# Graph neural network, third layer: degree and adjacency applied to x first, then both projections into one bank

## The edit

x2 now goes as the stationary operand against a constant `graph` of 256 columns, whose first 128 columns are the diagonal matrix of the degrees and whose last 128 are the transposed adjacency, in plain fp32. The result is x2 transposed, once scaled by degree and once multiplied by the adjacency, in two banks; each is split into high and low parts. The products with Wi and Wj then add up in one PSUM bank, and one VectorE addition joins x2b. The product with `adj_t`, the tiles `mj`, one use of a bank, and one VectorE addition are gone. ORDER is new for every engine. The uses of the ring behind it are counted one lower throughout.

```diff
@@ -35,11 +35,11 @@
-    "pe": "BABBDBCADCDCBCDACABCBDADBDAACAABBAACAACDBCCDC",
-    "act": "BADCABDBCABCCAABDABABABDAADDBCDCAAAABBDAAACCACDCABCDB",
-    "dve": "DCAADADBBDDDBBDACACBCBACACCCADADBAADAAABABCBDBDCDCCBCBBD",
-    "pool": "ACBABDBCABADAABBC",
-    "sp": "BXCBDXD",
+    "pe": "BABBBDCABCDDCCACBADCBADDBAAAABDBDCACACAACCBC",
+    "act": "ABBDBCDABCACCABADBAAABBDAADDBDCAACDDAABBCAACACACABCDB",
+    "dve": "CDDAABDBADDBBDAACCBBAACCDDCCDCAAADABDAAAACBBBCBCCCDBBDB",
+    "pool": "ABCBADBDCABAAABBC",
+    "sp": "BBCXDDX",
...
@@ -285,8 +284,8 @@
         pt1 = sb("pt1", [P, T, HC * P], F32)
         o1 = rpair("o1", [P, C, G])
 
-        xt2 = sb("xt2", [P, 2, C, G], F32R)
-        mj = rpair("mj", [P, T, D])
+        xt2 = sb("xt2", [P, 2, C, T, 2, P], F32R)
+        graph = sb("graph", [P, 2, P], F32)
         xt3 = sb("xt3", [P, C, G], F32)
         h3 = sb("h3", [P, T, D3 + 2], F32)
         h3x = sb("h3_swapped", [P, D3], F32)
...
@@ -300,7 +299,7 @@
             return Banks(psum[:, i:i + 2, :], [sem(f"{name}_full{k}") for k in range(2)],
                          [sem(f"{name}_free{k}") for k in range(2)], uses)
 
-        RA, RB, RC, RD = ring("a", 0, 11), ring("b", 2, 9), ring("c", 4, 11), ring("d", 6, 10)
+        RA, RB, RC, RD = ring("a", 0, 11), ring("b", 2, 9), ring("c", 4, 11), ring("d", 6, 9)
 
 
 
...
@@ -748,29 +746,28 @@
             def last(g, first=False):
 
 
-                cols(RD, g, 0, xt2, xt2_hi)
-                yield
-                RD.arrived(act, g, 1)
-                sc_.activation(mj[0][:, :, :], RD.bank(1).rearrange("p (t n) -> p t n", t=T), ACT.Copy).then_inc(mj_hi, 1)
-                yield
+                for c in range(C):
+                    RD.arrived(act, g, c)
+                    sc_.activation(xt2[:, 0, c].rearrange("p t k n -> p (t k n)"), RD.bank(c), ACT.Copy).then_inc(xt2_hi, 1)
+                    yield
                 inverse_std(2 * g + 1, mv2, rs2, var2_ready, safe2, rstd2_ready)
                 yield
+                RD.arrived(act, g, 3)
+                RD.release(sc_.activation(xt3[:, :, :].rearrange("p c n -> p (c n)"), RD.bank(3), ACT.Copy), 3)
...
@@ -824,7 +821,8 @@
             setup.link(ve.tensor_tensor(tmpc[:, 2:3], tmpc[:, 0:1], tmpc[:, 1:2], ALU.mult))
             setup.link(ve.tensor_scalar(row_ok[:, :], tmpc[:, 2:3], 0.0, 1.0, ALU.mult, ALU.add))
             ve.tensor_scalar(degb_bc[:, :], degb_bc[:, :], deg[:, 0:1], None, ALU.mult).then_inc(set_dve, 1)
-            dve.wait_ge(set_dve, 13)
+            ve.tensor_scalar(graph[:, 0, :], ident32[:, :], deg[:, 0:1], None, ALU.mult).then_inc(set_dve, 1)
+            dve.wait_ge(set_dve, 14)
 
             ch_a = Chain(dve, a_chain, 4)
             ch_b = Chain(dve, b_chain, 10)
...
@@ -979,7 +977,8 @@
 
                 if not first:
                     dve.wait_ge(x2b_ready, g)
-                    RD.arrived(dve, g - 1, 0)
+                    for c in range(C):
+                        RD.arrived(dve, g - 1, c)
                 for b in range(2):
                     RC.arrived(dve, g, 4 + b)
                     ch.add(ve.tensor_reduce(smax[:, 0, 8 * b:8 * b + 8], RC.bank(4 + b).rearrange("p (m n) -> p m n", n=NODES),
...
@@ -1014,24 +1013,17 @@
 
                 ch = ch_d
                 ch.start(g)
-                cols_low(RD, g, 0, xt2, xt2_hi)
-                yield
-
-                dve.wait_ge(mj_hi, g + 1)
-                RD.release(ve.tensor_tensor(mj[1][:, :, :], RD.bank(1).rearrange("p (t n) -> p t n", t=T),
-                                           mj[0][:, :, :].bitcast(F32), ALU.subtract), 1)
-                yield
+                for c in range(C):
+                    dve.wait_ge(xt2_hi, C * g + c + 1)
+                    RD.release(ve.tensor_tensor(xt2[:, 1, c].rearrange("p t k n -> p (t k n)"), RD.bank(c),
+                                               xt2[:, 0, c].rearrange("p t k n -> p (t k n)").bitcast(F32), ALU.subtract), c)
+                    yield
 
                 dve.wait_ge(x2b_ready, g + 1)
                 RD.arrived(dve, g, 2)
-                RD.release(ve.scalar_tensor_tensor(y2, RD.bank(2).rearrange("p (t n) -> p t n", t=T), deg[:, 0:1], x2b,
-                                                   ALU.mult, ALU.add), 2)
+                RD.release(ve.tensor_tensor(y2, RD.bank(2).rearrange("p (t n) -> p t n", t=T), x2b, ALU.add), 2)
                 yield
                 RD.evacuated(dve, g, 2)
-                RD.arrived(dve, g, 3)
-                RD.release(ve.tensor_tensor(y2, RD.bank(3).rearrange("p (t n) -> p t n", t=T), y2, ALU.add), 3)
-                yield
-                RD.evacuated(dve, g, 3)
                 yield from moments(ch, y2, st2, mv2, held2, var2_ready)
                 dve.wait_ge(var2_ready, 2 * g + 1)
                 dve.wait_ge(rstd2_ready, 2 * g + 1)
...
@@ -1316,49 +1308,56 @@
             def last(g, first=False):
 
 
-                cols(RD, g, 0, x2, x2_ready)
-                yield
-                RD.evacuated(pe, g, 0)
-                rows(RD, g, 1, xt2, [wm[s][:, 1] for s in range(2)], D)
-                yield
-                rows(RD, g, 2, xt2, [wm[s][:, 0] for s in range(2)], D)
-                yield
-                RD.evacuated(pe, g, 1)
-                RD.acquire(pe, g, 3)
-                for s in range(2):
-                    last = te.matmul(RD.bank(3), adj_t[:, :], mj[s][:, :, :].rearrange("p t n -> p (t n)"), start=(s == 0), stop=(s == 1))
-                RD.filled(last, 3)
-                yield
-
-                cols(RD, g, 4, x3, x3_ready)
-                yield
-                RD.evacuated(pe, g, 4)
-                RD.acquire(pe, g, 5)
+                pe.wait_ge(x2_ready, g + 1)
+                for c in range(C):
+                    RD.acquire(pe, g, c)
+                    for t in range(T):
+                        last = te.matmul(RD.bank(c)[:, t * G:t * G + G], x2[:, t, c * P:c * P + P], graph[:, :, :].rearrange("p k n -> p (k n)"),
+                                         start=True, stop=True)
+                    RD.filled(last, c)
+                yield
+                for c in range(C):
+                    RD.evacuated(pe, g, c)
+                RD.acquire(pe, g, 2)
+                for t in range(T):
+                    for k in range(2):
+                        for c in range(C):
+                            last = mm3(RD.bank(2)[:, t * D:t * D + D], [xt2[:, s, c, t, k, :] for s in range(2)],
+                                       [wm[s][:, k, c, :] for s in range(2)], k == 0 and c == 0, k == 1 and c == C - 1)
+                    if t == 0:
+                        yield
+                RD.filled(last, 2)
+                yield
+
+                cols(RD, g, 3, x3, x3_ready)
+                yield
+                RD.evacuated(pe, g, 3)
+                RD.acquire(pe, g, 4)
                 for t in range(T):
                     for c in range(C):
-                        last = te.matmul(RD.bank(5)[:, t * (D3 + 2):(t + 1) * (D3 + 2)], xt3[:, c, t * P:t * P + P],
+                        last = te.matmul(RD.bank(4)[:, t * (D3 + 2):(t + 1) * (D3 + 2)], xt3[:, c, t * P:t * P + P],
                                          w3[:, c, :], start=(c == 0), stop=(c == C - 1))
-                RD.filled(last, 5)
-                yield
...
```

More of the change, by code:

```diff
@@ L160, in build_program @@
         ident32 = sb("ident32", [P, P], F32)
-        adj_t = sb("adj_t", [P, P], F32R)
         deg = sb("deg", [P, 1], F32)
@@ L368, in build_program @@
         o_hi = sem("o_hi")
-        mj_hi = sem("mj_hi")
         h3_swapped = sem("h3_swapped")
@@ L461, in last @@
             def last(g, first=False):
-                RD.evacuated(sp, g, 5)
+                RD.evacuated(sp, g, 4)
                 sp.dma_start(h3x[0:NODES], h3[NODES:P, 0, 0:D3]).then_inc(h3_swapped, 16)
@@ L490, in _ @@
             po.memset(same[:, :].bitcast(F32), 0.0).then_inc(pool_set, 1)
-            po.memset(adj_t[:, :].bitcast(F32), 0.0).then_inc(pool_set, 1)
+            po.memset(graph[:, :, :], 0.0).then_inc(pool_set, 1)
             pool.wait_ge(pool_set, 4)
@@ L504, in _ @@
             pool.wait_ge(const_loaded, 16 * 13)
-            pool.wait_ge(set_dve, 13)
+            pool.wait_ge(set_dve, 14)
             def heads(g, first=False):
@@ L569, in last @@
                 yield
-                RD.arrived(pool, g, 4)
+                RD.arrived(pool, g, 3)
                 po.tensor_tensor(x3[:, :, D3:D], h3[:, :, 0:D3], x3[:, :, D3:D], ALU.add).then_inc(half_ready, 1)
@@ L594, in _ @@
             act.wait_ge(pool_set, 10)
-            act.wait_ge(set_dve, 13)
+            act.wait_ge(set_dve, 14)
             def positive(g, ring, u, e, f, done):
@@ L748, in last @@
             def last(g, first=False):
-                cols(RD, g, 0, xt2, xt2_hi)
-                yield
-                RD.arrived(act, g, 1)
```

(56 more changed lines are left out.)

## The program it belongs to

```python
x = _layernorm(x + L0(x, adj, ...))   # graph attention, 4 heads, then one head of 256, then feed-forward
x = _layernorm(x + L1(x, adj, ...))   # dot-product attention, 8 heads of 32
x = _layernorm(x + L2(x, adj, W, b))
x = _layernorm(x + L3(x, adj, W, a))  # graph attention to 128 features, beside the projection itself

def L2(x, adj, W, b):
    Wi, Wj = (W[:, :Din], W[:, Din:])
    mi = jnp.einsum('bkd,od->bko', x, Wi)
    mj = jnp.einsum('bkd,od->bko', x, Wj)
    a = adj.astype(x.dtype)
    deg = a.sum(axis=1)
    return deg[None, :, None] * (mi + b) + jnp.einsum('ij,bjo->bio', a, mj)
```

## Where the time went without the edit

| | before |
|---|---|
| time, median of 3 (us) | 1490.27 (1487.18 to 1495.67) |
| profiled execution: time, span (us) | 1492.89, 1490.2 |
| TensorE (PE) busy, share of the span | 1266.1 us, 85% |
| VectorE (DVE) busy | 1047.9 us, 70% |
| ScalarE (ACT) busy | 896.5 us, 60% |
| GpSimd (POOL) busy | 640.9 us, 43% |
| granted TensorE clock, mean | 0.965 of full |

### Its profile

One profiled execution on the slowest core, in us unless ns is written; L12 is line 12 of the kernel. 1 busy time (PEld: TensorE's weight loads), 2 busy tenths in 40 slices (PEclk: granted clock), 3 DMA queues, 4 the chain that ended last, 5 costly groups with the idle time before them and its releaser, 6 DMA issues. The chain is left out here.

```text
span 1490.2 us, 40013 instructions
## 1 busy us (share of the span) xinstructions
PE 1266.1 (85%) x13984; PEld 1159.7 (78%) x13984; DVE 1047.9 (70%) x2620; ACT 896.5 (60%) x2794; POOL 640.9 (43%) x571
## 2 busy tenths in 40 slices
PE   0168899999999999999999999999999999998864
PEld 0057788888888888888888888888888888887753
DVE  4324667777777877777777787777777777877553
ACT  1234466666666667766666666677666666666431
POOL 2023444444554554444445455444444554553320
PEclk9998799999999999999999999999999999999875
DMA  3210011111111111111111110111111111100000
GB/s 118 84 32 29 23 39 44 44 39 33 44 37 44 32 35 44 44 44 44 37 35 44 37 44 23 44 44 44 44 44 29 43 40 41 41 26 24 24 13 16
DMA packets 68957, 59.32 MB, mean 40 GB/s; under 512 B 6625, under 2 KB 68513, under 8 KB 68801
## 3 DMA queue, kind: packets, MB, share of 16 engines
q1 hardware_dynamic: 68432, 58.22, 13.5%
q0 software_dynamic: 496, 0.73, 0.2%
HBM read 40.05 MB, written 8.39 MB: 33 GB/s over the span
## 5 line engine op out<-in xcount | busy, mean ns | idle before, releaser
L520 POOL TENSOR_TENSOR heads_lo<-work,heads_hi 128x512 fp32r<-128x512 f32 x128 | 170.4, 1331 | 68.1 <-ACT heads_hi L661 66.3
L851 DVE TENSOR_SCALAR work<-work 128x256 f32<-128x256 f32 x320 | 167.5, 572 | 40.0 <-ACT work L669 38.7
L1073 PE MATMUL psum<-share,w_heads_hi 128*128 128x256 f32 x512 | 150.8, 295 | 5.2 <-DVE share L899 4.0
L667 ACT ACTIVATE work<-work,eps 128x2 f32<-128x2 f32 x160 | 46.9, 293 | 177.9 <-DVE work L842 175.1
L1073 PE MATMUL psum<-w_out_hi,heads_hi 128*128 128x258 f32 x512 | 151.1, 295 | 0.9 <-DVE work L951 0.9
L1075 PE MATMUL psum<-share,w_heads_lo 128*128 128x256 f32 x512 | 145.6, 284 | 0.0
L1074 PE MATMUL psum<-share,w_heads_hi 128*128 128x256 f32 x512 | 145.3, 284 | 0.0
L1074 PE MATMUL psum<-w_out_lo,heads_hi 128*128 128x258 f32 x512 | 145.0, 283 | 0.0
L1075 PE MATMUL psum<-w_out_hi,heads_lo 128*128 128x258 f32 x512 | 144.5, 282 | 0.0
L567 POOL TENSOR_TENSOR diag<-work,eye 128x128 f32<-128x128 f32 x32 | 12.8, 399 | 287.2 <-ACT work L765 287.2
L837 DVE BATCH_NORM_STATS2 work<-work 128x6 f32<-128x256 f32 x320 | 118.9, 414 | 13.2 <-POOL work L546 11.9
(11 more groups left out here) (216 smaller groups left out, 4724.2 us busy)
## 6 DMA issues: line engine op xcount, KB each, us to landing
work<-x_dram SPq DMA_DIRECT2D x64, 256.0 KB, 2.8
work<-xT_dram SPq DMA_DIRECT2D x32, 256.0 KB, 2.9
x_swapped<-x_dram SPq DMA_DIRECT2D x64, 128.0 KB, 3.1
out_dram<-work SPq DMA_DIRECT2D x32, 256.0 KB, 2.2
wh_swapped<-wh SPq DMA_DIRECT2D x64, 64.0 KB, 2.0
v32x<-v SPq DMA_DIRECT2D x64, 64.0 KB, 2.1
h_swapped<-h SPq DMA_DIRECT2D x64, 32.0 KB, 1.8
work<-w_heads_dram SPq DMA_DIRECT2D x1, 1024.0 KB, 5.7
```

What stands on the lines that cost most here:

```text
L520: po.tensor_tensor(ht[1][:, C * h:C * h + C, :], hf[h % 2], ht[0][:, C * h:C * h + C, :].bitcast(F32), ALU.subtract).then_inc(ht_lo, 1)
L667: sc_.activation(rs[:, :, 0], mv[:, :, 1], ACT.Ln, bias=eps[:, 0:1]).then_inc(safe, 1)
L851: add[t](ve.tensor_scalar(dst[:, t, :], src[:, t, :], mv[:, t, 0:1], rs[:, t, 0:1], ALU.subtract, ALU.mult))
L1073: te.matmul(out, lhs[0], rhs[0], start=start, stop=False)
```

## On the chip

The kernel needs nearly the same time, 0.32% more.

| | before | changed |
|---|---|---|
| time, median (us) | 1490.24 (20 runs, 1487.18 to 1495.67) | 1494.21 (20 runs, 1491.65 to 1502.59) |
| ratio | | 1.0032, 95% interval 1.0021 to 1.0043 |
| profiled execution: time, span (us) | 1492.89, 1490.2 | 1491.65, 1489.3 |

The account below looks back on a forecast made before the run. TensorE was taken to bound the steady loop: 1.0 + 0.6 - 2.1 = -0.5 us per group, -16 us over 32 groups, part given back for a new wait, giving 1478 us; range 1452 to 1514 us.

Parts of the forecast that it names:

- fp32 products: Third layer, TensorE: four plain fp32 products of 256 columns, 1.9 us, replace 0.9 us of work; net +1.0 us per group.
- wait for the last layer's diagonal: TensorE, last layer: 0.75 us per group, to grow by some 0.6 us because the transposes that filled it come after.
- wait for o_lo: TensorE, second layer's output projection: 1.3 us per group, mostly closed by 12 feed-forward products (1.4 us) right ahead.
- wait ahead of L1183 (the swapped wh): TensorE at L1183: 0.8 us per group, mostly closed by head products and x3 transposes placed ahead of it.
- The new wait: TensorE at the last layer's probabilities, asked for sooner: an unsized wait, for which part of the 16 us gain was given back.
- TensorE's work plus its waits make the group: Steady loop: TensorE, busy nine tenths or more, sets about 42 us per group, some 3 us of it waits.

## Review

### Why the prediction was wrong

The prediction said 1478 us, faster by 0.8%; the kernel took 1494.2 against 1490.2 us. It forecast 0.5 us less per group of 256 rows, and the group became 0.32 us longer (41.05 to 41.37 us). A group here is one pass of the steady loop, measured from start to next start on TensorE.

The main cause of the outcome: the new order of TensorE's work closes two waits of together 2.2 us per group as intended, but the new fp32 products fill 1.1 us of that, and a longer wait for the last layer's diagonal (0.35), two new waits for ScalarE (0.82) and the rest of the pieces (0.27) add 1.4 us. The 1.1 us could not be had in this order: with plain transposes in place of the products the group stayed at 41.39 us, since a chain through the other engines, which makes the first layer's output x1, ends there. The other part could. With only the last layer's logits moved one piece later on TensorE, so that four transposes stand in the wait for the diagonal again, the kernel took 1478.8 us and 40.95 us per group, which is 0.9% under the time before. The sign of the result hung on that 0.42 us.

What a group gained and lost, from start to next start on TensorE in groups of the two traces that ran at full clock (o_lo is the low part of the second layer's attention output, wh a projection of the first layer that a DMA copies with swapped partitions, v the second layer's values, xt3 the transposed x3 of the last layer):

| term | predicted, us | measured, us |
|---|---|---|
| fp32 products for transposes and adjacency product, with the wait for x1 behind them | +1.0 | +1.08 |
| wait for o_lo | -1.3 | -1.32 |
| wait ahead of L1183 (the swapped wh) | -0.8 | -0.88 |
| wait for the last layer's diagonal | +0.6 | +0.35 |
| wait for xt3, split off by ScalarE | 0 | +0.38 |
| head transposes and the wait for v behind them | 0 | +0.44 |
| all other pieces, taken together | 0 | +0.27 |
| sum | -0.5 | +0.32 |

The 0.27 us were not traced one by one; one part of it is a block of 12 feed-forward products, 1.41 us in one piece before and 0.71 + 0.80 us in two now.

Point by point:

- The waits for o_lo and the swapped wh were to close, since 12 feed-forward products fill the one, and products of the heads with the transposes of x3 the other. Right, in sign and size.
- The fp32 products were priced at 1.9 us. Issued twice in a row they took 0.216 us per instruction, 1.73 us for the eight of a group; the price was a little high, and 0.2 us of wait for x1 behind them made the block as long as forecast. The Trainium skill, "FP8 and Floating Point Precision", section "TensorE Precision Notes", has true FP32 as four passes through the array; by that, an estimate for four calls of 256 columns at 2.4 GHz is 4 x 4 x 256 / 2.4 = 1707 ns, 1.71 us, and the trace agrees with 1.73 us.
- The wait for the diagonal was to grow by 0.6 us, as the transposes that had filled it come after it. Right in mechanism, high in size.
- The new wait was looked for at the last layer's probabilities, and none came there. This is the step that failed: "I give part of it back for a new wait at the last layer's probabilities" named one wait, small, at the wrong place, and the 0.82 us per group of two others, for v and for xt3, were not in the sum. One of them comes from the change of the algebra itself. Before, the adjacency product of 0.54 us stood between the v projection and the second layer's logits, and ScalarE's copy of v (0.60 us, from 814.41) was done by the time they started at 815.17. With the product gone, the copy starts at 817.49 and the logits wait for it until 818.14; the profile has 0.25 us of it as idle, and from start to start it is 0.44 us. ScalarE and TensorE before, then after:

```profile
814.41 0.60 ACT L728 ACTIVATE v<-psum 128x512 f32<-128x512 f32 x1
...
815.17 0.71 PE L1258 MATMUL psum<-mask,ident 128*128 128x512 f32 x2
```

```profile
817.49 0.60 ACT L726 ACTIVATE v<-psum 128x512 f32<-128x512 f32 x1 [0.58 <-PE psum L1067]
...
818.14 0.73 PE L1250 MATMUL psum<-mask,ident 128*128 128x512 f32 x2 [0.25 <-ACT v L726]
```

With the new third layer under the old order this wait is there as well (5.7 us from 300 to 1300 us), and with the old third layer it is in neither order. The other, for xt3, 0.36 us of idle time, comes with the new order: with the old third layer under the new order it is there (6.8 us), with the new third layer under the old order it isn't.

- That TensorE's work plus its waits make the group was half right. A second limit, a chain over VectorE, GpSimd and ScalarE from the last feed-forward product to the transposes of x1, is reached at 10.3 us in the new order, where the feed-forward product comes later than before (the same stretch was 11.7 us, with x1 ready at 10.5). With the old third layer under the new order it was 10.3 us too. With transposes in place of the fp32 products, over 0.8 us less TensorE work per group, the stretch stayed 10.33 us and the kernel took 1497.0 us: nothing gained. With the gamma operation in that chain cut to 8 columns as well it took 1471.6 us, and the stretch fell to 9.54 us. Outside that stretch the group took 31.0 to 31.1 us in the changed kernel and in both of these. So in this order the fp32 products, 1.73 us, cost no more than transposes that take 0.87 us, and a cheaper way to the same values would not have helped. Twice the products cost the full amount over the 0.2 us that was still free (1.5 us per group, 1554.7 us in all).
- The 10.3 us are no fixed price of the chain either. Its last step, VectorE's normalization of 256 columns, takes 1.25 us there, beside a GpSimd operation of 1.04 us that starts 0.06 us after it; with no GpSimd operation beside it, it takes 0.41 us. By this, an estimate, moving that GpSimd operation would make x1 ready 0.84 us sooner. In the changed kernel that is worth only the 0.2 us for which TensorE waits behind the fp32 products; with something cheaper than the products in their place it would be worth more. No run tried it.
- Start and end of the kernel weren't in the sum. In the profiled executions they got 12.5 us shorter together (183.3 to 177.5 us ahead of the loop, 155.7 to 149.0 us behind it), which took the loop's 11.7 us back in these two executions. Without that the kernel would have been slower by about 1%. The shorter start and end come with the order: together they took 327.8 us with the old third layer under the new order and 340.8 us with the new third layer under the old one, against 339.0 us before and 326.5 us after (one profile each).
- TensorE's busy time rose by 33 us, which shows the added products and none of the waits. The Trainium skill, "Trainium Kernel Development and Optimization", section "Performance Expectations", calls matmul busy time a bad metric for the distance to the roofline, because matmuls are pipelined. The trace agrees: the wait of 0.2 us for x1 behind the fp32 products is in no idle time of the profile, and shows only in the start times.

What stays open: which pieces of the start and end got shorter under the new order, and why the number of stretches at half the TensorE clock differs between kernels.

### What to carry to other kernels

When instruction streams of fixed order are rearranged, price each wait where it will stand: who produces what this piece needs, when, and which other pieces lie between; a piece that is removed may have been the cover of somebody else's copy, as the adjacency product was for the copy of v. Then look for loops that leave the busiest engine and come back to it. The time from a piece that feeds such a chain to the piece that needs its end has a floor, and moving the first one later spends the slack. In such a chain compare each step with the same operation elsewhere: one that takes three times as long points at what runs beside it. Before making a block on the busy engine cheaper, put something cheaper in its place for one run: if the time stays, the block was standing in a wait.

### What the runs showed of the hardware

The granted TensorE clock drops to half, 1.2 GHz, in stretches of 3.4 us even in the middle of a loop in which TensorE is 93% busy (929 of 1000 us in the kernel before). From the windows of the kernel before (window, length, busy time of PE, PEld, DVE, ACT, POOL, granted clock):

```profile
818.00:819.00 1.00, 0.47 (x32) 0.34 (x24) 1.00 (x3) 0.88 (x3) 0.00 (x0) 1.00 0.28 71
819.00:820.00 1.00, 0.71 (x13) 0.74 (x14) 1.00 (x2) 0.00 (x0) 0.00 (x0) 1.00 0.00 0
...
821.00:822.00 1.00, 1.00 (x12) 1.00 (x14) 0.91 (x2) 0.62 (x2) 0.00 (x0) 0.60 0.00 0
822.00:823.00 1.00, 1.00 (x9) 0.78 (x8) 0.78 (x3) 0.22 (x1) 0.00 (x0) 0.50 0.00 0
...
824.00:825.00 1.00, 1.00 (x8) 0.97 (x7) 1.00 (x3) 0.19 (x1) 0.00 (x0) 0.69 0.00 0
```

TensorE had idled for about 0.8 us around 819 us, and the drop came some 2 us later, at 821.2. The same wait, for the swapped wh, stands in every group of that kernel, and this was the only one in its loop that a drop followed. A group with such a stretch took 1.5 to 1.6 us longer than one without (a single one, the first of its loop, 2.5 us). The profiled loops had none (old algebra in the new order; logits later), one (before), three (changed), five (transposes, with and without the short gamma operation), eleven (products twice) and twelve (new algebra in the old order). In the last two it was 17 and 20 us of the loop, as much as the effect that was looked for; a difference of a few us between two kernels has to be read from groups without such a stretch.

A VectorE operation on SBUF can take three times as long beside a GpSimd one: the normalization of 128x256 (L849) took 0.40 to 0.42 us in the 158 cases of the changed kernel from 200 to 1300 us with no GpSimd operation beside it, and 1.25 us in the 26 groups in which GpSimd's L508 started 0.06 us after it, ending 0.15 us behind L508 each time. In the one group in which L508 started 0.08 us after it, it took 0.41 us. A start that moves by a few hundredths of a microsecond can so change an instruction's time by 0.84 us.
